# Cross-attention keys and values made in an earlier stretch, the last routing round in two halves, and 39 expert tiles, in a two-layer decoder

## What was changed

- The keys and values of the last cross attention for pairs 2 to 7 are made at the end of A (five pairs) and the start of B (one), written to DRAM as `xkv`, and fetched in C; pairs 0 and 1 still make theirs in C.
- In A and C the last round of choosing is cut into two halves of one pair each; `CHOICES` has five entries.
- D works on 39 tiles where it had 40.
- The bias of the values is added at their eviction by VectorE; GpSimd's bias add (`bv`) goes.
- `AT_C` is a new table; `AT_A` stays, with `AT_HALF` and `AT_AHEAD` beside it.

```diff
-NT1 = NSEQ * P * 2 // P + E1
+NT1 = (NSEQ * P * 2 + E1 * (P - 1)) // P
+OWN = 2
+KEPT = NG - OWN
+IN_FIRST = 5
+CHOICES = [slice(RS * n, RS * n + RS) for n in range(NROUND - 1)] + [slice(NSEQ - RS, NSEQ - GS), slice(NSEQ - GS, NSEQ)]
...
+AT_HALF = {
+    "choose": (91.1, 99), "gap": (91.5, 99.4), "count": (93, 105.1), "weights": (91.3, 105.5),
+    "disp0": (92, None), "disp1": (92, None), "disp2": (92, None), "disp3": (92, None),
+    "disp4": (None, 106), "disp5": (None, 106), "disp6": (None, 106), "disp7": (None, 106),
+}
+AT_AHEAD = {
+    "k": (86.5, 94.3, 105.4, 105.6, 105.8), "v": (94.2, 105.3, 105.5, 105.7, 105.9),
+    "ki": (92, 106, 107, 108, 109), "vi": (106, 107, 108, 109, 110),
+}
+class Ahead:
...
+    def keys_tensor(self, n):
+        pe = self.c.nc.tensor
+        if n == 0:
+            pe.wait_ge(*self.weights.at(0))
+            pe.wait_ge(*self.four.at(0))
+        if n == 4:
+            pe.wait_ge(*self.two.at(0))
+        if n >= 2:
+            pe.wait_ge(*self.k_in.at(n - 2))
+        by_channel(self.c, self.bank(n), self.w[:, 0, :, :], self.ctx[n]).then_inc(*self.k_mm.up())
...
+    def store_sync(self, n):
+        sp = self.c.nc.sync
+        sp.wait_ge(*self.k_in.at(n))
+        sp.wait_ge(*self.v_in.at(n))
+        sp.dma_start(self.dram["xkv"][n, :, :], self.rows[n]).then_inc(*self.stored.up())
...
 # stretch B
+            if e == 0:
+                pe.wait_ge(*ahead.k_in.at(KEPT - 1))
+                pe.wait_ge(*ahead.v_in.at(KEPT - 1))
...
+        for e in range(NB):
+            rows_sync(e)
+        for n in range(IN_FIRST, KEPT):
+            ahead.keys_tensor(n)
+            ahead.values_tensor(n)
+            ahead.keys_scalar(n)
+            ahead.values_vector(n)
+        for n in range(KEPT):
+            ahead.store_sync(n)
...
 # stretch C
+            if g >= OWN:
+                sp.wait_ge(*xs.at(g - 1))
+                sp.dma_start(xk_t[:, :, :].rearrange("p c t -> p (c t)"), dram["xkv"][g - OWN, :, 0:KD * GT]).then_inc(*s_keys.up())
+                sp.wait_ge(*xo.at(g - 1))
+                sp.dma_start(xv_t[:, :, :].rearrange("p s d -> p (s d)"), dram["xkv"][g - OWN, :, KD * GT:2 * KD * GT]).then_inc(*s_values.up())
...
-            yield at("xk")
-            pe.wait_ge(*s_ct[g % 2].at(g // 2))
-            if g:
+            if g < OWN:
+                yield at("xk")
+                pe.wait_ge(*s_ct[g].at(0))
+                if g:
+                    pe.wait_ge(*two.v_in.at(g - 1))
+                by_channel(c, MIX, w.wc[:, 1, :, :], ct[g]).then_inc(*xk.up())
+                yield at("xv")
+                pe.wait_ge(*xk_in.at(g))
+                by_token(c, MIX, w.wc[:, 2, :, :], ct[g]).then_inc(*xv.up())
...
-            yield at("bv")
-            pool.wait_ge(*mix.xn.at(g))
-            pool.tensor_tensor(xg, xg, w.rows[:, 1:2, :].to_broadcast([P, GS, D]), ALU.add).then_inc(*bv_in.up())
```

More of the change, by code:

```diff
@@ L394, in __init__, with in_round, route_choose @@
             c.tally(name + x) for x in ("gap", "ex", "chosen", "places", "pr", "slot"))
-def route_choose(c, r, con):
-    v = c.nc.vector
+CHOICES = [slice(RS * n, RS * n + RS) for n in range(NROUND - 1)] + [slice(NSEQ - RS, NSEQ - GS), slice(NSEQ - GS, NSEQ)]
+def in_round(n):
+    first = CHOICES[n].start % RS
+    return slice(first, first + CHOICES[n].stop - CHOICES[n].start)
+def route_choose(c, r, con, n):
+    v, at = c.nc.vector, in_round(n)
+    size = at.stop - at.start
     v.wait_ge(*c.dv.now())
-    for s in range(RS):
+    for s in range(at.start, at.stop):
         m = v.max(out=r.m8[:, s, :], in_=r.lg[:, s, :])
@@ L404, in route_choose @@
     v.wait_ge(*c.dv.now())
-    v.tensor_tensor(r.gap[:, :], r.m8[:, :, 1], r.m8[:, :, 0], ALU.subtract).then_inc(*r.gap_in.up())
-    for s in range(RS):
+    v.tensor_tensor(r.gap[:, at], r.m8[:, at, 1], r.m8[:, at, 0], ALU.subtract).then_inc(*r.gap_in.up())
+    for s in range(at.start, at.stop):
         m = v.max_index(out=r.i8[:, s, :], in_max=r.m8[:, s, :], in_values=r.lg[:, s, :])
@@ L409, in route_choose @@
     v.wait_ge(*c.dv.now())
-    v.tensor_copy(r.idx[:, :, :], r.i8[:, :, 0:2]).then_inc(*c.dv.up())
+    v.tensor_copy(r.idx[:, at, :], r.i8[:, at, 0:2]).then_inc(*c.dv.up())
     v.wait_ge(*c.dv.now())
-    v.tensor_tensor(r.oh[:, :, :, :].rearrange("p s k e -> p (s k) e"), con["iota"][:, None, 0:r.n_exp].to_broadcast([P, 2 * RS, r.n_exp]),
-                    r.idx[:, :, :].rearrange("p s k -> p (s k)")[:, :, None].to_broadcast([P, 2 * RS, r.n_exp]), ALU.is_equal).then_inc(*c.dv.up())
+    v.tensor_tensor(r.oh[:, at, :, :].rearrange("p s k e -> p (s k) e"), con["iota"][:, None, 0:r.n_exp].to_broadcast([P, 2 * size, r.n_exp]),
+                    r.idx[:, at, :].rearrange("p s k -> p (s k)")[:, :, None].to_broadcast([P, 2 * size, r.n_exp]), ALU.is_equal).then_inc(*c.dv.up())
     v.wait_ge(*c.dv.now())
-    v.tensor_tensor(r.ohs[:, :, :], r.oh[:, :, 0, :], r.oh[:, :, 1, :], ALU.add).then_inc(*r.chosen.up())
+    v.tensor_tensor(r.ohs[:, at, :], r.oh[:, at, 0, :], r.oh[:, at, 1, :], ALU.add).then_inc(*r.chosen.up())
 def route_gap(c, r, n):
+    at = in_round(n)
     c.nc.scalar.wait_ge(*r.gap_in.at(n))
-    c.nc.scalar.activation(r.gap[:, :], r.gap[:, :], ACT.Exp).then_inc(*r.ex.up())
+    c.nc.scalar.activation(r.gap[:, at], r.gap[:, at], ACT.Exp).then_inc(*r.ex.up())
 def route_count(c, r, con, n, total, bank):
-    pe = c.nc.tensor
+    pe, part = c.nc.tensor, in_round(n)
     pe.wait_ge(*r.chosen.at(n))
-    for s in range(RS):
+    for s in range(part.start, part.stop):
         at = c.ps[:, bank, r.n_exp * s:r.n_exp * s + r.n_exp]
         pe.matmul(at, con["before_bf"], r.ohs[:, s, :], start=True, stop=False, skip_group_check=True)
-        for q in range(s):
+        for q in range(part.start, s):
             pe.matmul(at, con["ones_bf"], r.ohs[:, q, :], start=False, stop=False, skip_group_check=True)
@@ L437, in route_weights @@
 def route_weights(c, r, n, total, bank):
-    v = c.nc.vector
+    v, at = c.nc.vector, in_round(n)
     v.wait_ge(*r.ex.at(n))
-    v.tensor_scalar(r.den[:, :], r.gap[:, :], 1.0, None, ALU.add).then_inc(*c.dv.up())
+    v.tensor_scalar(r.den[:, at], r.gap[:, at], 1.0, None, ALU.add).then_inc(*c.dv.up())
     v.wait_ge(*c.dv.now())
-    v.reciprocal(r.w[:, :, 0], r.den[:, :]).then_inc(*c.dv.up())
+    v.reciprocal(r.w[:, at, 0], r.den[:, at]).then_inc(*c.dv.up())
     v.wait_ge(*c.dv.now())
-    v.tensor_tensor(r.w[:, :, 1], r.gap[:, :], r.w[:, :, 0], ALU.mult).then_inc(*c.dv.up())
+    v.tensor_tensor(r.w[:, at, 1], r.gap[:, at], r.w[:, at, 0], ALU.mult).then_inc(*c.dv.up())
     v.wait_ge(*r.places.at(n))
-    by = c.ps[:, bank, 0:RS * r.n_exp].rearrange("p (s e) -> p s e", e=r.n_exp)
+    by = c.ps[:, bank, r.n_exp * at.start:r.n_exp * at.stop].rearrange("p (s e) -> p s e", e=r.n_exp)
     for k in range(2):
-        m = v.tensor_tensor(r.pr[:, :, k, :], r.oh[:, :, k, :], by, ALU.mult)
+        m = v.tensor_tensor(r.pr[:, at, k, :], r.oh[:, at, k, :], by, ALU.mult)
     m.then_inc(*r.pr_in.up())
-    for s in range(RS):
+    for s in range(at.start, at.stop):
         v.tensor_tensor(total, total, r.ohs[:, s, :], ALU.add).then_inc(*c.dv.up())
@@ new lines, with __init__, place, bank @@
+class Ahead:
+    def __init__(self, c, dram):
+        self.c, self.dram = c, dram
+        self.weights, self.four, self.two = c.tally("ah_w", 3, 16), c.tally("ah_c4", 4, 16), c.tally("ah_c2", KEPT - 4, 16)
+        self.k_mm, self.v_mm, self.k_in, self.v_in = (c.tally("ah_" + x) for x in ("km", "vm", "ki", "vi"))
+        self.stored = c.tally("ah_st", KEPT, 16)
+    def place(self, t, region):
+        free = Take(region)
+        self.w, self.bv, self.bk = free.take(2, KD, D), free.take(D), free.take(KD)
+        free.used = KD * 2 * DI
+        self.ctx = [free.take(KD, GT) for n in range(4)]
+        free.used = KD * 2 * DI + KI * (64 + DI)
+        self.ctx += [free.take(KD, GT) for n in range(KEPT - 4)]
+        keys = t.kp[:, :, :, :].rearrange("p c j t -> p (c j t)")
+        rows = [t.arena[:, 2 * KD * GT * n:2 * KD * GT * (n + 1)] for n in range(4)]
+        rows += [keys[:, 2 * KD * GT * n:2 * KD * GT * (n + 1)] for n in range(KEPT - 4)]
+        self.rows = rows
+        self.k = [x[:, 0:KD * GT].rearrange("p (c t) -> p c t", c=KD) for x in rows]
+        self.v = [x[:, KD * GT:2 * KD * GT].rearrange("p (s d) -> p s d", s=GS) for x in rows]
+    def bank(self, n):
+        return 2 * (n % 2)
+    def load_sync(self, ts):
+        sp, dram = self.c.nc.sync, self.dram
+        for t in ts:
+            sp.wait_ge(*t.win.at(NROUND - 1))
+        sp.dma_start(self.w, dram["wc"][:, 1:3]).then_inc(*self.weights.up())
+        sp.dma_start(self.bk, dram["cols"][:, 1]).then_inc(*self.weights.up())
+        sp.dma_start(self.bv, dram["bv"].partition_broadcast(P)).then_inc(*self.weights.up())
+        for t in ts:
+            sp.wait_ge(*t.bcp.at(NROUND - 1))
+            sp.wait_ge(*t.dl.at(NROUND - 1))
```

(233 more changed lines are left out.)

52 lines of the change are left out of this document (24 added, 28 removed), and 187 rows, old and new, of the table AT_C.

## What the kernel has to compute

```python
# layer 0
x = x + gated_conv(layernorm(x))
x = x + cross_attention_16_heads(q=layernorm(x), k=ctx, v=ctx)
x = x + moe_32_experts_top2(layernorm(x))        # capacity 154 rows for each expert
# layer 1
x = x + causal_attention_with_adaptive_temperature(layernorm(x))
# cross attention of one head, on the fixed context:
K = ctx @ Wk.T + bk;  V = ctx @ Wv.T + bv        # depend on inputs alone
Q = layernorm(x) @ Wq.T + bq
att = Q @ K.T * 256 ** -0.5 + (b_risk + b_prio - b_impl) * phi
x = x + softmax(att) @ V
# last block: rms norm, rotary attention, rms norm, 8 experts, top 2, no capacity
x = x + x_attn
x = x + moe_8_experts_top2(rmsnorm(x))
```

## Baseline

| what | before |
|---|---|
| median of 3 runs | 1604.38 us (1593.96 to 1606.16) |
| profiled execution | 1590.51 us, span 1588.7 us |
| busy of the span: TensorE, VectorE, ScalarE, GpSimd | 1328.1, 790.8, 694.2, 527.0 us |
| 360 to 400 us (end of A): TensorE busy, granted clock | 17.15 of 40 us, 0.72 |
| 400 to 440 us (start of B) | 31.92 of 40 us, 0.81 |
| 840 to 900 us (C): TensorE, GpSimd busy, clock | 51.89, 53.79 of 60 us, 1.00 |
| 900 to 960 us (C) | 53.40, 47.82 of 60 us, 0.97 |
| 1020 to 1080 us (C) | 54.20, 41.40 of 60 us, 0.97 |
| 1280 to 1320 us (end of C): TensorE busy, clock | 12.85 of 40 us, 0.69 |
| last eight dispatches of C | start 1307.07 to 1316.03 us |

### Profiler output for the unedited kernel

How to read it: one execution, slowest core, us unless ns; L and a number is a source line. 1 busy time by engine, 2 the same in 40 slices (tenths; PEclk the granted TensorE clock), 3 DMA queues, 4 the chain that set the end, 5 groups by cost and what they waited for, 6 DMA issues and landing times. The chain is left out here.

```text
span 1588.7 us, 22939 instructions
## 1 busy us (share of the span) xinstructions
PE 1328.1 (84%) x8419; PEld 991.3 (62%) x8419; DVE 790.8 (50%) x1750; ACT 694.2 (44%) x1261; POOL 527.0 (33%) x790
## 2 busy tenths in 40 slices
PE   5888898984799999986579888989888745999994
PEld 4566575753799999983346565665565532666662
DVE  3575766765111211124567879867764441333334
ACT  3454554643232232223457777786665431222220
POOL 1103030221000000006879888776673311111112
PEclk9999999997799999996689999999999887999997
DMA  8654280900577777712000010000002421111114
GB/s 317 252 130 135 62 203 5 241 21 10 174 262 269 262 262 270 284 53 91 4 5 18 18 35 10 31 11 8 31 1 97 157 86 54 44 44 44 41 37 159
DMA packets 65166, 168.37 MB, mean 106 GB/s; under 512 B 7465, under 2 KB 42163, under 8 KB 54945
## 3 DMA queue, kind: packets, MB, share of 16 engines
q1 hardware_dynamic: 51088, 138.10, 26.7%
q0 software_dynamic: 6528, 16.09, 3.0%
q10 hardware_dynamic: 7440, 12.71, 2.2%
HBM read 123.64 MB, written 45.06 MB: 106 GB/s over the span
## 5 line engine op out<-in xcount | busy, mean ns | idle before, releaser
L956 ACT ACTIVATE b_ht<-ps,b_b 128x154 f32<-128x154 f32 x256 | 85.2, 386 | 200.9 <-PE ps L923 186.5
L2038 PE MATMUL ps<-experts,d_xt 128*128 x320 | 152.7, 600 | 1.6 <-ACT d_xt L2024 1.6
L923 PE MATMUL ps<-b_xet,ring 128*128 128x154 f32 x1024 | 145.5, 301 | 1.9 <-ACT b_ht L956 1.9
L923 PEld LDWEIGHTS ps<-b_xet,ring 128*128 128x128 f32 x1024 | 140.1, 195 | 2.0 <-DVE b_xet L964 2.0
L971 DVE TENSOR_SCALAR b_yt<-ps,b_b 128x154 f32<-128x154 f32 x64 | 21.2, 374 | 241.3 <-PE ps L936 241.3
L936 PE MATMUL ps<-b_ht,ring 128*128 128x154 f32 x1024 | 139.7, 294 | 0.4 <-DVE b_yt L971 0.4
L936 PEld LDWEIGHTS ps<-b_ht,ring 128*128 128x128 f32 x1024 | 136.2, 189 | 0.6 <-issue 0.6
L2008 POOL DMA_INDIRECT y<-d_yd,d_to x40 | 39.4, 984 | 211.9 <-DVE d_yd L2095 211.9
L1278 DVE TENSOR_REDUCE c_mx<-ps 128x8 f32<-128x1024 f32 x64 | 77.8, 1216 | 57.2 <-PE ps L1225 57.1
L1396 POOL MEMSET experts<- 128x480 f32 x2 | 1.0, 507 | 313.9 <-POOLq L869 313.9
L1241 PE MATMUL ps<-cf,experts 128*128 128x128 f32 x512 | 72.5, 289 | 18.5 <-ACT experts L1311 10.9
(11 more groups left out here) (318 smaller groups left out, 2886.5 us busy)
## 6 DMA issues: line engine op xcount, KB each, us to landing
ring<-in_w SPq DMA_DIRECT2D x64, 1024.0 KB, 5.2
xd<-zero SPq DMA_DIRECT2D x6, 3120.0 KB, 24.2
a_kp<-in_ctx_k SPq DMA_DIRECT2D x8, 1024.0 KB, 5.5
experts<-in_wd SPq DMA_DIRECT2D x1, 7424.0 KB
d_xd<-xd SPq DMA_DIRECT2D x40, 130.0 KB, 2.1
xe<-zero SPq DMA_DIRECT2D x1, 4928.0 KB, 28.4
b_xe<-xe SPq DMA_DIRECT2D x32, 154.0 KB
ye<-b_ye ACTq DMA_DIRECT2D x32, 154.0 KB
```

The source lines that it names most:

```text
L923: r = pe.matmul(ps[:, b, CAP * (m % 2):CAP * (m % 2) + CAP], w1r[:, slot, k, P * m:P * m + P], xet[:, e % 2, k, :], start=(k == 0), stop=( ...
L956: r = a.activation(ht[:, e % 2, m, :], ps[:, b, CAP * (m % 2):CAP * (m % 2) + CAP], ACT.Gelu, bias=b1[:, e, m:m + 1])
L2038: m = pe.matmul(ps[:, b, :], xt[:, j % 2, k, :], w13[:, bass.ds(e, 1), at:at + F1], start=(k == 0), stop=(k == KD - 1))
```

## Expected

TensorE was taken to bound the attention stretch. Projections 24 us, half rounds 10 and one tile 6 sum to 40, less about 2 of loss: 38 us, from 1604 to 1566 us, range 1550 to 1586.

## Measured

Faster: a run takes 3.4% less time than it did.

The kernel with the change takes 1547.11 us in the median (1545.39 to 1551.77), the one before 1605.27 us beside it; the ratio is 0.9657 (95% interval 0.9615 to 0.97), by that ratio faster by 55 us of 1605 (the medians themselves are 58 us apart). The forecast was 38 us, and the time lies 3 us under the range that was given.

A forecast was written before the change was run, and what follows sets the result against it.

The forecast's parts named there:

- The step that failed: Attention stretch: TensorE bounds it, so taking out six pairs' key and value projections saves about 24 us.
- The term that was left out: Attention stretch: new order table only a danger, its waits cancelling the saving; with delayed experts 1610 us, chance of slower 0.02.
- Half rounds: Ends of the first and attention stretches: choosing by halves lets four dispatches go early, 5 us each, 10 us together.
- One tile less: Last stretch: one tile fewer saves one period of the chain, 5.8 us.
- Cost of the early projections: End of first stretch: early projections fill TensorE's 20 us gap; at the low clock they delay experts, zero to 5 us loss.

## Review

### Why the prediction found the direction and missed the size

**The main cause is the new order of the queues in the attention stretch (its table of planned times, `AT_C`); only with it did the removed TensorE work count.** With the projections moved and everything else of the change, but the old order table, the kernel took 1591.9 us; with the new table 1547.1 and, measured again, 1549.9 us. With nothing moved (half rounds and 39 tiles alone) and the old order it took 1583.7 us, so that in the old order the move itself cost 8 us. Which of the reordered pieces bring the gain is not shown.

**The step that failed: that TensorE bounds the attention stretch, so that six pairs' projections are worth 24 us there.** It was read from TensorE's busy share of 53 in 60 us. In the old order the removed work did not shorten the stretch: 25.4 us of products left it, TensorE was busy 15.6 us less, as the rest of its products ran slower (granted clock 0.89 against 0.91), and idle 16.8 us more, and the stretch went from 604.2 to 605.5 us. TensorE's waits for ScalarE at two lines rose from 8.2 to 16.3 and from 7.3 to 11.9 us, though the forecast said that ScalarE would not be the limit. In the new order the same work does count: with products of that size put back, results unused, the kernel took 1567.1 us against 1549.9 us beside it, 17.2 us. So the term was 17 us where I had 24, and it depends on the order of the queues.

A busy TensorE was not yet a full one. The Trainium skill (Trainium Kernel Development and Optimization, Best Practices) says to judge how far TensorE is from its limit by its share of peak arithmetic and the busy share of weight loads, and not by the busy share of products. For the old order the trace agrees: in the attention stretch of the kernel before, products were busy 478.9 of 588.0 us (81%), weight loads 316.9 us (54%), and in that order nothing came back when work left. But with the change the shares are alike, 454.5 (81%) and 302.7 (54%) of 564.0 us, and there products put back lengthened the stretch by nearly all that they took; so neither busy share tells the two orders apart.

**The term that was left out: the order table, counted as nothing for the gain and only as a danger.** Two runs bracket its share. The run with idle products has the new order and TensorE's old amount of work, and took 1567.1 us; the moved projections in the old order, with less of that work, took 1591.9 us. That is 25 us for the order (on two chips; by the ratios to the kernel before, 0.974 and 0.9949, 2.1% or 33 us). Against the kernel with nothing moved (1583.7 us, 0.9905) it is 17 to 26 us. Together, moving and reordering brought 34 to 44 us over the kernel with nothing moved (by the medians and by the ratios), where the forecast had 24 less 2: that is where the missing 17 us lie. A part shows at the end: the last pair's logits come 18.6 us after those of the pair before it (545.4 and 564.0 us into the stretch), in the kernel before 26.1 us, and 30.0 us in the old order with half rounds and nothing moved. So up to 4 us of the share may belong to the times that I gave the half rounds of choosing in the old table. By the Trainium skill (PSUM — Partial Sum Buffer, Engine vs sequencer instructions) the queues of ScalarE, VectorE and GpSimd are strictly first in, first out, and TensorE's products start in program order. The trace agrees: with the move alone the last logits came 605.5 us into the stretch where they had come at 604.2, and the freed time stood partly as idle time in the same queue until the table was made anew.

The split of the 42 to 45 us between order and freed work is shown only for TensorE's part. The full projections, with their evictions and the wait between keys and values, were not tried in the new order.

**Half rounds: right.** The forecast was 5 us at each of two ends. With the last round whole, the change took 1558.1 us, 8 to 11 us more (16 to 20 by the ratios to the kernel before). From the last logits of the first stretch to the first fetch of the second it took 23.9 us instead of 16.8 and 19.4 (with nothing moved 14.1, where the kernel before took 20.8), and from the last logits of the attention stretch to the last stretch 23.7 instead of 17.2 us.

**One tile less: right.** The last stretch went from 263.6 and 265.3 to 258.5 us, for one period of 5.82 us. Half rounds and 39 tiles alone, with nothing moved, gave 1583.7 us where the kernel before took 1600.6 us: 17 us, forecast 16.

**Cost of the early projections: right.** The forecast was zero to 5 us. With the old order kept, the first two stretches together took 3.3 us more with the move than without (399.2 + 309.8 against 398.4 + 307.4), in one profile of each. In the first of them the early keys delay the last count, and the eviction of early values ends last: with half rounds alone it takes 14.1 us from the last logits to the first fetch of the second stretch, with the early projections 16.8 to 19.4 us. But with the gap filled (TensorE busy 19.0 of the 20 us before 400 us, where it had been 2.9) the granted clock from 400 to 420 us was 1.00 where it had been 0.63, and the first expert's products took 4.41 us instead of 7.13 us.

**The baseline.** The profile from which the durations came was one of the shorter executions of the kernel before (1590.5 us; its medians beside three sets of runs were 1605, 1601 and 1611 us). Its attention stretch took 588.0 us; in a second profile, of 1600.8 us, it took 600.5 us. Against the shorter one the forecast's 38 us look exact (38.7 us between the spans, and 588.0 - 564.0 = 24.0 us in the attention stretch, just the forecast term); against the medians 17 us are missing, and the agreement was chance: the failed step and the short baseline cancelled.

### What to carry to other kernels

Where several chains are woven into in-order queues by hand or by a table, work taken from the busiest engine may be worth nothing until the order is planned again for what is left, as here: run the lighter work in the old order once, and the new order with idle work of the old size, and the two shares stand apart. A busy share near 90% in products (here 53 of 60 us) did not show that the engine was the limit; look whether its idle time grows when the work leaves. Before the forecast is taken from one profile, compare its own time with the median: here it was 15 us under it.

### What the runs showed of the hardware that was not expected

The kernel before spreads by 19 us in 34 executions on one chip (1589.13 to 1607.91 us) with the mean granted clock, 0.940 to 0.923; on a second chip it reached 1614.35 us at 0.919. The change spreads less: its eight executions lie between 1545.39 and 1551.82 us, at 0.939 to 0.944.

In the second stretch, B (32 experts), the longest stall of TensorE comes from ScalarE's queue, which issues the loads of the next stretch's weights. Three loads of a single number to all partitions (`beta`) hold it longest, 9.59 us with the change and 7.43 us before. ScalarE's timeline, of the change:

```profile
630.05 9.59 ACTq L1204 DMA_DIRECT2D weights<-in_beta  x3
...
641.79 0.39 ACT L1104 ACTIVATE b_ht<-ps,b_b 128x154 f32<-128x154 f32 x1 [16.75 <-issue]
```

and of the kernel before:

```profile
637.67 7.43 ACTq L1048 DMA_DIRECT2D weights<-in_beta  x3
...
646.19 0.67 ACT L956 ACTIVATE b_ht<-ps,b_b 128x154 f32<-128x154 f32 x2 [14.40 <-DVE b_ye L978]
```

TensorE then waited 4.2 us (with the change) and 1.9 us (before) for ScalarE, and ran the expert's products in 7.33 and 6.11 us instead of 4.41. This gave back, in the profile of the change, about what its earlier start of B (3.8 us) had won: one expert to the next but one took 25.6 us there (629.08 to 654.67) and 22.0 us before (635.83 to 657.85). No run isolated it, and why these three loads hold the queue is not shown.
